# Mixture-of-experts stage on one core: turns of rows and results, additions and casts placed at other steps of the schedule

## What was changed

Only the tables of steps differ; no instruction is added or taken away. TensorE turns the fetched rows of units 6, 7 and 8 at steps 18, 22 and 26 instead of 19, 23 and 27 (unit 5 stays at 15); ScalarE's copy of them stays where it was, and VectorE's split of them goes from steps 18, 22, 26, 30 to 17, 21, 25, 29. The turn of a unit's result stays at 12, 14, 16 and 18 for units 0 to 3 and goes one step later for units 4 to 10 (21, 25, ... 45 instead of 20, 24, ... 44). VectorE's `combine` goes one step earlier for units 0 to 3 (14, 16, 18, 20) and keeps its step for the others. The six casts of h that VectorE does in ScalarE's place go from steps 24, 28, ... 44 to 26, 30, ... 46.

```diff
-        DVE_HIGH, DVE_HIGHS_FROM = 0, 6
+        DVE_HIGHS = {n for n in range(6 * HCH, STEPS) if n % HCH == 2}
...
-        XE_TURN_AT = {HCH * m - 5: m for m in SPARSE_UNITS}
-        XE_HIGH_AT = {n + 2: m for n, m in XE_TURN_AT.items()}
-        XE_LOW_AT = {n + 3: m for n, m in XE_TURN_AT.items()}
+        XE_TURN_AT = {15: 5, 18: 6, 22: 7, 26: 8}
+        XE_HIGH_AT = {17: 5, 21: 6, 25: 7, 29: 8}
+        XE_LOW_AT = {17: 5, 21: 6, 25: 7, 29: 8}
         COPY_OUT_AT = {HCH * (m + 1) + 2: m for m in range(UNITS - 1)}
-        TURN_AT = {max(KEPT_AT - 2 + 2 * m, HCH * (m + 1)): m for m in range(UNITS - 1)}
-        COMBINE_AT = {min(n + 3, STEPS - 1): m for n, m in TURN_AT.items()}
+        TURN_AT = {max(KEPT_AT - 2 + 2 * m, HCH * (m + 1) + 1): m for m in range(UNITS - 1)}
+        COMBINE_AT = {n + 2: m for n, m in TURN_AT.items()}
...
         def by_dve(n):
 
-            return n % HCH == DVE_HIGH and n >= HCH * DVE_HIGHS_FROM
+            return n in DVE_HIGHS
```

## What the kernel has to compute

```python
idx1, idx2 = best and second best of softmax(xt @ Wg)            # 8 experts
xe[e, pos] = rows of the tokens that chose expert e               # capacity C = 512
h  = gelu(einsum('ecd,edf->ecf', xe, W1) + b1)                    # hidden width F = 512
ye = einsum('ecf,efd->ecd', h, W2) + b2
out = ye[idx1, pos1] * w1 * keep1 + ye[idx2, pos2] * w2 * keep2
x = x + out
```

## Where the time went without the edit

| what | value |
|---|---|
| time, median of 3 runs | 149.08 us (148.94 to 149.4) |
| the profiled execution's own time | 149.56 us |
| its span in the trace | 147.8 us |
| TensorE busy with matmuls | 125.6 us, 85% |
| VectorE busy | 105.9 us, 72% |
| ScalarE busy | 90.3 us, 61% |
| GpSimd busy | 94.6 us, 64% |
| granted TensorE clock, mean | 0.993 of full speed |

### One profiled run, no edit

The page is one execution under the profiler, slowest core; times in us unless marked ns, Lnnn a source line. Parts: engine busy times, 40 slices in busy tenths (PEclk is TensorE's granted clock), DMA queues, the critical chain, the costliest instruction groups (busy, mean ns, idle before and its releaser), DMA issues.

```text
span 147.8 us, 2961 instructions
## 1 busy us (share of the span) xinstructions
PE 125.6 (85%) x1053; PEld 95.7 (65%) x1053; DVE 105.9 (72%) x228; ACT 90.3 (61%) x170; POOL 94.6 (64%) x138
## 2 busy tenths in 40 slices
PE   6786689859999989999999887969696999999930
PEld 2345457647878767877678666758484877878710
DVE  1478986969999559548998938476564857749573
ACT  4254525143335397589959667575849688797950
POOL 8739999986778767740017777789755465572360
PEclk9999999999999999999999999999999999999997
DMA  4894004453413331051001323462001000001822
GB/s 115 256 345 150 0 7 118 131 144 92 106 42 107 95 95 48 18 155 27 0 0 36 53 39 52 58 40 13 0 18 32 18 17 23 9 8 30 251 71 74
DMA packets 15789, 10.69 MB, mean 72 GB/s; under 512 B 1456, under 2 KB 14384, under 8 KB 15776
## 3 DMA queue, kind: packets, MB, share of 16 engines
q1 hardware_dynamic: 14464, 8.67, 20.2%
q0 software_dynamic: 1024, 1.49, 6.8%
q10 hardware_dynamic: 288, 0.37, 1.0%
HBM read 7.39 MB, written 3.74 MB: 75 GB/s over the span
## 4 chain that ended last, share of the span: by engine, by line
PE 31%; POOL 19%; DVE 19%; issue 11%; ACT 6%; DMA 3%; POOLq 0%; DVEq 0%; ACTq 0%; SPq 0%
PE score L1054 5%; POOL w_lo L482 4%; PE score L1056 4%; PE score L1055 4%; PE bank L1056 4%; PE bank L1054 4%; PE bank L1055 4%; DVE shifted L773 3%; PE bank L1293 3%; POOL shifted L556 2%; DVE h_lo L815 2%; ACT score L625 2%; POOL xrow L497 2%; POOL w_hi L479 2%; DMA shifted<-mixed_rows 2%
## 5 line engine op out<-in xcount | busy, mean ns | idle before, releaser
L815 DVE TENSOR_TENSOR h_lo<-score,h_hi 128x512 fp32r<-128x512 f32 x48 | 32.7, 687 | 22.3 <-ACT h_hi L632 22.0
L625 ACT ACTIVATE score<-score,pb 128x512 f32<-128x512 f32 x48 | 31.7, 661 | 11.4 <-PE score L1056 10.8
L611 ACT ACTIVATE probs<-bank 128x512 f32<-128x512 f32 x24 | 13.5, 596 | 23.7 <-PE bank L1125 23.7
L632 ACT ACTIVATE h_hi<-score 128x512 fp32r<-128x512 f32 x42 | 25.1, 598 | 1.3
L543 POOL DMA_INDIRECT mixed_rows<-xn,row_of x16 | 15.8, 990 | 11.8 <-DVE xn L983 8.1
L482 POOL TENSOR_TENSOR w_lo<-w_raw,w_hi 128x512 fp32r<-128x512 f32 x16 | 20.6, 1285 | 1.3
L1054 PE MATMUL bank<-h_hi,w_lo 128*128 128x512 f32 x48 | 19.3, 403 | 0.2 <-DVE h_lo L815 0.2
L1056 PE MATMUL bank<-h_hi,w_hi 128*128 128x512 f32 x48 | 18.9, 394 | 0.0
L1055 PE MATMUL bank<-h_lo,w_hi 128*128 128x512 f32 x48 | 18.8, 391 | 0.0
L523 POOL DMA_INDIRECT X<-x_rows,row_of x8 | 8.4, 1051 | 14.9 <-DVE row_of L945 12.8
L1125 PE MATMUL bank<-cst,shifted 128*128 128x128 f32 x96 | 13.5, 277 | 0.7 <-ACT probs L611 0.7
(11 more groups left out here) (165 smaller groups left out, 260.3 us busy)
## 6 DMA issues: line engine op xcount, KB each, us to landing
w_raw<-in_w SPq DMA_DIRECT2D x16, 256.0 KB, 2.9
x_rows<-xrow SPq DMA_DIRECT2D x17, 64.0 KB, 1.6
mixed_rows<-y_sb SPq DMA_DIRECT2D x4, 256.0 KB, 5.2
shifted<-mixed_rows SPq DMA_DIRECT2D x4, 256.0 KB, 3.9
X<-in_x SPq DMA_DIRECT2D x2, 256.0 KB, 4.8
mixed_rows<-xn,row_of POOLq DMA_INDIRECT x16, 2.1
out<-X SPq DMA_DIRECT2D x1, 256.0 KB, 2.3
out<-X SPq DMA_DIRECT2D x2, 128.0 KB, 1.9
```

Source lines behind the costliest of these rows:

```text
L611: nc.scalar.activation(probs[:, t % 2, j * QUAD * P:(j + 1) * QUAD * P], turned_bank[u % 2][:], ACT.Exp, scale=SCALE).then_inc(exp_done, 1)
L625: nc.scalar.activation(score[:, r, :], score[:, r, :], ACT.Gelu, bias=B("b1")[:, at:at + 1]).then_inc(gelu_done, 1)
L632: nc.scalar.activation(h_hi[:, r, :], score[:, r, :], ACT.Copy).then_inc(h_hi_done, 1)
L815: nc.vector.tensor_tensor(h_lo[:, r, :], score[:, r, :], h_hi[:, r, :].bitcast(f32), ALU.subtract).then_inc(h_done, 1)
```

## A guess before measuring

TensorE was taken to set the pace, with waits at fixed places of its order. Removing 3.8, 1.42 and 0.48 us gives 5.7 us, less about 0.5 us at the end: 149.1 - 5.2 = 143.9 us, range 142.6 to 146.2.

## Measured

Change in run time: -4.3%.

| | before | after |
|---|---|---|
| time, median of four runs each | 149.18 us (148.94 to 149.40) | 142.62 us (142.29 to 143.25) |
| ratio, 95% interval | | 0.9565 [0.9528, 0.9603] |
| profiled execution's own time; its span | 149.56 us; 147.8 us | 142.29 us; 140.5 us |
| TensorE busy, share | 85% | 88% |
| GpSimd idle for VectorE's passing on of results | 8.1 us | 0.3 us |

What follows compares the result with a forecast made beforehand.

Steps and rivals of the forecast that it cites:

- The step that named the wrong cause: Units 6 to 8, TensorE: the 1.05 us wait for ScalarE's result copy goes with turning results a step, about 1.4 us, later.
- the size from periods: Units 6 to 8: 8.03 us each against 6.11 plus at most 0.66, so at least 1.26 us goes three times, 3.8 us.
- Unit 5's first product and the first addition: TensorE's waits of 1.42 us for the split of fetched rows and 0.48 us for unit 0's addition both go.
- 0.5 us charged at the end: Unit 8's result turns 1.4 us later, ending near 127.7, so VectorE's passing on at 127.45 slips by about 0.5 us.
- The rival: ScalarE's and VectorE's fixed orders only move the wait; late turn costs 0.5 us: 149.6 us; chances: same 0.03, slower 0.04.

## Afterwards

### Why the forecast held, and where its reasons did not

**What made the kernel faster.** The kernel went from 149.18 to 142.62 us. In a sparse unit, an expert that takes only the rows sent to it, TensorE turns (transposes) the fetched rows, ScalarE copies their high part and VectorE splits off the low part. Moving only the turns of units 6 to 8 and the splits of all four sparse units, one step each, gave 4.92 us (149.57 to 144.65); the turns alone gave 3.63 us (149.57 to 145.94), the splits alone 1.56 us (149.46 to 147.90). Before, ScalarE's copy of the fetched rows stood ahead of a gelu that had its product, and waited for the turn: 6.4 us over four units, and after the change 1.9 us, all of it in the first, whose turn stays. All that followed in ScalarE's order came late, the copy of a unit's result with it, and TensorE waited 1.05 us for that copy three times; after the change it does not wait there.

**The rest: earlier additions.** With only the turns and splits of the fetched rows moved, TensorE still waited 0.48 and 0.90 us for additions of units 0 and 2, and GpSimd 2.5 us for results of sparse units. With the earlier additions and the moved casts on top, and the turns of results as before, the kernel took 142.37 us, 2.3 us less, and none of these waits is left. Putting the casts back in the whole change left 142.71 us, so by themselves they gave nothing there. The additions were not run by themselves: that they gave most of the 2.3 us is argued from the waits that went.

**The step that named the wrong cause.** The prediction credited the three 1.05 us waits for a result's copy to turning results a step later. That piece alone made the kernel slower, 154.16 us, and taking it out of the changed kernel left 142.37 us, no slower. A waiter that is moved behind its wait only exposes the next one: the product behind it needed the split, which hung on the same late turn of the rows, and waited 1.85 us. What had to move was the start of the chain.

**The step that held: the size from periods.** The prediction compared a sparse unit's 8.03 us, from one turn of a result to the next, with a dense unit's 6.11 us, which holds no wait, and asked for at least 1.26 us from each of three units. It was 1.64 us (6.39 us after). This comparison does not need to know which piece ends the wait, and that the change held the right piece too was luck as far as the reasons given go. The forecast of 143.9 us, range 142.6 to 146.2, held only at the edge, with 142.62 measured.

The term was too small by 3 x 0.38 = 1.1 us. The larger part of the 0.38 is that the second group of transposes was priced at its length, 0.66 us, while the next matmul starts 0.35 us after such a group does (97.01 to 97.36 in the changed kernel). Unit 5's first product and the first addition were forecast at 1.90 us and gave 2.08, and 0.5 us charged at the end did not show. That makes 1.8 us, where the gain of 6.56 us between the medians is 1.4 us above the 5.2 forecast; the two traced executions, from which these terms are read, lie 7.27 us apart.

**The rival did not come true.** It said that the copy of the rows stays at its step, so that the wait only moves and the time is 149.6 us. The step of that copy in ScalarE's order was never the trouble; its input came late. What the rival describes is what happened when only the turns of results moved.

**The cost at the end.** The prediction charged 0.5 us because the result of unit 8, the last sparse one, is turned later and VectorE passes it on later; its own figures, a turn that ends at 127.7 against a start at 127.45, make 0.25 us. In the changed kernel VectorE did stand 0.52 us for that turn, and passed the result on at 120.58 us; with the early turn it came to it behind its own work of that step, at 120.63. Next to nothing of this reached the end, for GpSimd, which scatters the sparse results, was busy with the unit before until 121.55 us: its sixteen scatters run from 106.28 us on with gaps of at most 0.49 us, where before the change it waited 8.1 us for VectorE. From its first fetch of rows at 77.12 us to its last scatter GpSimd now has no longer gap, so a further gain on TensorE would likely not show; that was read from the trace, not tried.

### What to carry to other kernels

Where a matmul waits for another engine, look at what that engine did just before: if it idled behind an instruction ahead in its order, move what that instruction waits for, not the waiter. The size of such a gain is best read from the period of a stage against that of a like stage without the wait, with the extra work priced by the distance between starts. The parts of this schedule change did not add up: alone, the later turns of results cost 4.6 us, and in the whole change they cost nothing that shows.

### What was not expected of the hardware

With only the turns of results moved, TensorE's granted clock fell twice to its lower level of 1.2 GHz, each time shortly after a wait of 1.84 us: 0.72 of full speed on average from 106.4 to 112.6 us and from 116.4 to 122.5 us, matmuls of 0.63 us instead of 0.40. In the kernel before, with a wait of 1.05 us and a shorter one in each of these units, it stayed at 1.00. The four executions with the turns of results moved have a mean granted clock of 0.961 to 0.966; seven of the kernel before, measured beside it, have 0.974 to 0.992. In the traced execution the two falls cost 3.1 us, of the 4.6 us by which this kernel was slower. That the moved wait set it off is not shown: the first wait of 1.85 us in that run was not followed by a fall.
